# A two-layer graph network on one core: the skip product moved to the last stage, one scatter buffer, rows by broadcast loads

**Profile.** How to read it: one execution, slowest core, us unless ns; L and a number is a source line. 1 busy time by engine, 2 the same in 40 slices (tenths; PEclk the granted TensorE clock), 3 DMA queues, 4 the chain that set the end, 5 groups by cost and what they waited for, 6 DMA issues and landing times. The chain is left out here.

```text
span 6245.3 us, 96817 instructions
## 1 busy us (share of the span) xinstructions
PE 5043.1 (81%) x26820; PEld 2647.9 (42%) x26820; DVE 4287.0 (69%) x5835; ACT 1951.9 (31%) x4254; POOL 3904.4 (63%) x3564
## 2 busy tenths in 40 slices
PE   2349999999999999999999999788868888882000
PEld 1124444444444444444444444367755555551000
DVE  3248888888888888888888888655544444444555
ACT  1012222222222222222222222156644444442444
POOL 3147777777777777777777777400006666665555
PEclk9679999999999999999999999899988898886555
DMA  2321111111111111111111111177752332326998
GB/s 56 126 87 24 23 26 30 25 25 25 25 25 24 23 24 24 24 25 25 25 24 25 24 23 23 23 223 236 229 166 40 42 43 43 43 42 155 254 262 243
DMA packets 365664, 445.60 MB, mean 71 GB/s; under 512 B 207880, under 2 KB 290657, under 8 KB 365410
## 3 DMA queue, kind: packets, MB, share of 16 engines
q1 hardware_dynamic: 151009, 356.85, 18.9%
q0 software_dynamic: 214400, 84.80, 9.5%
HBM read 231.26 MB, written 208.27 MB: 70 GB/s over the span
## 5 line engine op out<-in xcount | busy, mean ns | idle before, releaser
L442 POOL TENSOR_TENSOR pz<-pz 128x500 f32<-128x500 f32 x1200 | 1467.7, 1254 | 736.6 <-DVE pz L672 539.4
L599 PE MATMUL acc<-px,w_dir 128*64 128x500 f32 x5600 | 1647.9, 584 | 0.5 <-DVE px L683 0.5
L683 DVE TENSOR_TENSOR px<-ring,a0T 128x1000 f32<-128x1000 f32 x800 | 947.2, 1194 | 337.0 <-PE ring L588 329.1
L588 PE MATMUL ring<-stk,sel_x 96*64 96x500 bf16 x5600 | 1118.5, 380 | 4.4 <-DVE pz L672 2.5
L607 PE MATMUL acc<-pz,sel_w 128*64 128x500 f32 x2400 | 822.0, 590 | 183.1 <-POOL pz L442 183.1
L683 DVE TENSOR_TENSOR px<-ring,a1T 128x1000 f32<-128x1000 f32 x600 | 714.0, 1197 | 246.4 <-PE ring L588 235.1
L672 DVE TENSOR_TENSOR pz<-ring,a1T 128x1500 f32<-128x1500 f32 x400 | 687.1, 1718 | 93.6 <-PE ring L576 92.8
L599 PEld LDWEIGHTS acc<-px,w_dir 128*64 128x64 f32 x5600 | 512.0, 136 | 456.5 <-issue 247.2
L1295 POOL DMA_INDIRECT xg<-x,idst x200 | 255.2, 1276 | 695.8 <-DMA ef<-in_edge_attr_dram 626.1
L672 DVE TENSOR_TENSOR pz<-ring,x1T 128x1500 f32<-128x1500 f32 x400 | 683.3, 1708 | 0.0
L588 PEld LDWEIGHTS ring<-stk,sel_x 96*64 96x64 bf16 x5600 | 356.8, 109 | 596.8 <-issue 409.7
(11 more groups left out here) (223 smaller groups left out, 7996.5 us busy)
## 6 DMA issues: line engine op xcount, KB each, us to landing
agg<-zero SPq DMA_DIRECT2D x25, 1500.0 KB
agg<-sk SPq DMA_DIRECT2D x50, 672.0 KB
al<-agg SPq DMA_DIRECT2D x50, 672.0 KB
bl<-agg SPq DMA_DIRECT2D x50, 672.0 KB
upd<-zero SPq DMA_DIRECT2D x8, 3906.2 KB
xn<-in_x_dram SPq DMA_DIRECT2D x50, 560.0 KB
un<-upd SPq DMA_DIRECT2D x50, 560.0 KB
x<-x1n SPq DMA_DIRECT2D x50, 560.0 KB
```

Source lines behind the costliest of these rows:

```text
L442: pool.tensor_tensor(p[:, k, :], p[:, k, :], p[:, 3 + k, :], ALU.add).then_inc(pool_done, 1)
L588: m = pe.matmul(to[64 * h:64 * h + 64, i, 0:W], sel[:, at + 64 * h:at + 64 * h + 64], of, start=True, stop=True)
L599: m = pe.matmul(acc0[at, 0:W], w_dir[:, n, :], (px0 if of == "x0" else px1)[:, i, h, :], start=(u in OPENS), stop=(u in CLOSES))
L683: dve.tensor_tensor(to, of[:, :, 0:W], by, ALU.mult).then_inc(op_done, 1)
```

**Old kernel.**

| | whole span |
|---|---|
| PE busy | 5043.1 us (81%) |
| DVE busy | 4287.0 us (69%) |
| POOL busy | 3904.4 us (63%) |
| ACT busy | 1951.9 us (31%) |
| DMA moved | 445.60 MB, mean 71 GB/s |
| al<-agg, bl<-agg, last stage | 50 issues each; a batch pair is 768 KB each |

**Task.**

```python
# layer 0, on edges: messages from x[dst] and edge_attr_4, summed at src, then a full tensor product with x
xj0, xj1 = _split(x[dst])
m0, m1 = _tp(xj0, xj1, e0, e1, wm000, wm011, wm101, wm110)
agg = segment_sum(_merge(m0 + d0, m1 + d1), src, N)
u0, u1 = _tp(x0, x1, a0, a1, wu000, wu011, wu101, wu110)   # a0, a1 = agg; zero where no edge ends
x = _layernorm(x + x + _merge(u0 + ud0, u1 + ud1))          # ud: linear map of x by lu0, lu1
# layer 1
skip_s = s @ W_skip0;  skip_v = einsum('nmi,mk->nki', v, W_skip1)     # s, v: x after layer 0
sh1 = sqrt(3) * edge_attr_3 / norm(edge_attr_3)
w = relu(edge_attr_64 @ W_fc1) @ W_fc2
tp = concat([w0 * xs, w3 * (xv . sh1), (w1 * xs) sh1, w2 * xv, w4 * cross(xv, sh1)])   # xs, xv = (x W_nl)[dst]
agg = segment_sum(tp, src, N) / 32
out = agg @ W_out + skip
x = _layernorm(x + concat([silu(out_s[:, :64]), sigmoid(out_s[:, 64:96]) * out_v]))
```

**Change tried.**

- The skip product (5 transposes, 12 products a batch) leaves the middle stage and is done in the last one, which adds it from PSUM to the loaded sums; its store and the second scatter buffer go. The last stage gets buffers for 8 batches in place of 4.
- In the second edge stage, the odd tile of a pair is summed into the even one where a `src` is in both (`eq` gets two more planes, ScalarE counts, VectorE makes the rows), so the two scatters of a pair go out together and wait for the pair before.
- `src` as rows (`srcT`) and the unit vectors as rows (`unitT`) are written to DRAM once and read back by broadcast loads; the transposes of `idxf`, and the `sel9` products, go.
- In both node stages TensorE runs 4 dummy products (`STIR`) ahead of the transposes of each batch; there are two sets of PSUM banks.
- In the second edge stage the hidden layer (`hidden`, `fc_low`) comes earlier in the order of work.

```diff
+STIR = 4
+def stir(pe, banks, identb, n):
+    for i in range(n):
+        pe.matmul(banks[i % 2][:, 0:512], identb[:, :], identb[:, :].unsqueeze(1).to_broadcast([128, 4, 128]),
+                  start=True, stop=True)
...
 # layer0_edges
+            sp.dma_start(idxrow[0:P, q, :, :].rearrange("p t e -> p (t e)"),
+                         srcT[:, ds(b * W, W)].to_broadcast([P, W])).then_inc(ld_row[q], 16)
...
-            if j == J_IDX:
-                hold(pe, idxf_ready, b + 1)
-                m = turn(bk, lambda t: idxf[0:P, q, t:t + 1].to_broadcast([P, P]), P, ident)
...
 # nodes_middle: n_turned, s_made and store_sk go
+            stir(pe, xbank[q % 2], identb, STIR)
+            turn_chunks(pe, xbank[q % 2], tiles(xn, q), ident).then_inc(xt_ready, 1)
...
 # layer1_edges
+        def load_units(b, q):
+            for k in range(3):
+                sp.dma_start(shT[32 * k:32 * k + 32, q, :, :],
+                             unitT[k:k + 3, ds(b * W, W)].unsqueeze(0).to_broadcast([32, 3, W])).then_inc(ld_sh[q], 16)
...
-            to = t % 2
-            if not (early(b, 1) and t < 2):
-                hold(pool, scat[to], b * 32 + t // 2 * 16)
-            pool.indirect_dma_start(agg[to], bass.IndirectOffsetOnAxis(ap=row[0:P, q, t:t + 1], axis=0),
-                                    osum[0:P, q, t, :], None, compute_op=ALU.add).then_inc(scat[to], 16)
+            if t % 2 == 0 and not (early(b, 1) and t == 0):
+                hold(pool, scat, b * 64 + t * 16)
+            pool.indirect_dma_start(agg, bass.IndirectOffsetOnAxis(ap=row[0:P, q, t:t + 1], axis=0),
+                                    osum[0:P, q, t, :], None, compute_op=ALU.add).then_inc(scat, 16)
...
-            for s in range(3):
-                bk = abk(i, A_SH + s)
-                pe.matmul(bk[0:V3, 0:W], sel9[:, s, :, :].rearrange("p k m -> p (k m)"),
-                          rT[:, :, :].rearrange("p t e -> p (t e)"), start=True, stop=True).then_inc(a_ready, 1)
...
+                pe.matmul(bk[0:P, 0:G], eq[0:P, q, even, :], o[0:P, even, :], start=True, stop=False)
+                pe.matmul(bk[0:P, 0:G], eq[0:P, q, T + h, :], o[0:P, odd, :], start=False, stop=True)
+                m = pe.matmul(bk[0:P, G:2 * G], eq[0:P, q, odd, :], o[0:P, odd, :], start=True, stop=True)
...
 # nodes_last
+            stir(pe, nbank[q % 2], identb, STIR)
+            turn_chunks(pe, nbank[q % 2], tiles(xl, q), ident).then_inc(nt_ready, 1)
...
+            apply_chunks(pe, sbank[q % 2], nT[:, q % 2, :, :], w_skip, V3, s_ready)
...
-            dve.tensor_tensor(tiles(al, q), tiles(al, q), tiles(bl, q), ALU.add).then_inc(added, 1)
+            for h in range(2):
+                a = tiles(al, q)[:, 2 * h:2 * h + 2, :].rearrange("p t f -> p (t f)")
+                dve.wait_ge(s_ready, b * 2 + h + 1)
+                dve.tensor_tensor(a, sbank[q % 2][h][0:P, 0:2 * G], a, ALU.add).then_inc(added, 1)
```

More of the change, by code:

```diff
@@ L341, in _ @@
         sp.dma_start(upd[N:N + P, :], zero[0:P, 0:D]).then_inc(zeroed, 16)
-        for a in agg:
-            sp.dma_start(a[N:N + P, :], zero[0:P, 0:2 * V3]).then_inc(zeroed_agg, 16)
+        sp.dma_start(agg[N:N + P, :], zero[0:P, 0:2 * V3]).then_inc(zeroed_agg, 16)
         for c in range(2):
@@ L710, in prep @@
             act.wait_ge(job_ready, job_no(b, j) + 1)
[L711 to L716, removed]
+            bk = small[j % 2]
+            if j == J_X0:
                 if not first:
@@ L818, in layer0_edges, with sweep_by @@
     ctx.close()
-def sweep4(eng, n, iteration):
-    for b in range(4):
+def sweep_by(eng, n, period, iteration):
+    loops = (n - 2 * period) // period
+    for b in range(period):
         iteration(b, b, n - b)
[L827 to L831, removed]
+    with eng.Fori(0, loops) as i:
+        for q in range(period):
+            iteration(period * i + period + q, q, 2 * period)
+    for b in range(period * (loops + 1), n):
+        iteration(b, b % period, n - b)
 def early(b, n):
@@ L871, in chunk_offsets, with turn_chunks, apply_chunks, copy_chunks @@
     return offsets, at
-def nodes_middle(nc, tools, x_v, upd_v, x1_v, agg_v, NBN, ident, identb, w_lin, w_skip):
+def turn_chunks(pe, banks, tiles, ident):
+    flat = tiles.rearrange("p t f -> p (t f)")
+    for c in range(5):
+        m = pe.transpose(banks[c // 4][:, c % 4 * P:(c % 4 + 1) * P], flat[:, 128 * c:128 * c + 128], ident[0:P, 0:P])
+    return m
+def apply_chunks(pe, banks, chunks, w, n0, done):
+    offsets, _ = chunk_offsets(n0)
+    for n, (c, r0, r1, h, parts) in enumerate(APPLY):
+        lo, hi, _ = result_columns(parts, n0)
+        m = pe.matmul(banks[h][0:P, lo:hi], chunks[r0:r1, c, :], w[r0:r1, offsets[n]:offsets[n] + hi - lo],
+                      start=(n == 0 or h != APPLY[n - 1][3]), stop=True, skip_group_check=True)
+        if n + 1 == len(APPLY) or h != APPLY[n + 1][3]:
+            m.then_inc(done, 1)
+def copy_chunks(act, banks, to, done):
+    act.activation(to[:, 0:4, :], banks[0][:, 0:4 * P].rearrange("p (c e) -> p c e", c=4), ACT.Copy).then_inc(done, 1)
+    act.activation(to[:, 4, :], banks[1][:, 0:P], ACT.Copy).then_inc(done, 1)
+STIR = 4
[3 more added lines that the diff above has]
+                  start=True, stop=True)
+def nodes_middle(nc, tools, x_v, upd_v, x1_v, NBN, ident, identb, w_lin):
     ctx = ExitStack()
     sb, bank, sem = tools(ctx)
-    G = 2 * V3
     assert NBN % 4 == 0 and NBN >= 8
@@ L889, in nodes_middle @@
     mv = sb("mv", [128, 2, T, 2])
-    sd = sb("sd", [128, T])
+    sd = sb("sd", [128, 2, T])
     eps = sb("eps", [128, 1])
-    eps_set = sem("eps_set")
     rs = sb("rs", [128, 2, T])
     off = sb("off", [128, 2, T])
[L896 to L899, removed]
+    xbank = [[bank(f"xbank{d}{i}") for i in range(2)] for d in range(2)]
+    ybank = [[bank(f"ybank{d}{i}") for i in range(2)] for d in range(2)]
     ld = [sem("ldn_even"), sem("ldn_odd")]
@@ L956, in _ @@
-        store_sk(NBN - 2, 2)
+        sweep_by(sp, NBN, 4, iteration)
         for s in range(2):
             sp.wait_ge(st_x[s], NBN // 4 * 32)
-            sp.wait_ge(st_s[s], NBN // 4 * 32)
     @block.tensor
     def _(pe):
[L964 to L977, removed]
@@ L989, in y_made @@
[L989 to L1002, removed]
@@ L1058, in normed @@
                 act.wait_ge(st_x[q // 2], (b - q) * 8)
-                act.wait_ge(nt_ready, b - 3)
-            for t in range(2, T):
+            for t in range(1, T):
                 act.activation(tiles(x1n, q)[:, t, :], y[0:P, q % 2, t, :], ACT.Identity, bias=off[0:P, q % 2, t:t + 1],
@@ L1134, in layer1_edges @@
     rhat = sb("rhat", [128, RE, 3])
-    rparts = sb("rparts", [128, RE, 3, 3], BF16)
+    far = sb("far", [128, NB * 2])
     fc2 = sb("fc2", [128, 2, 4, 128], F32R)
+    half = RE // 2
     with ExitStack() as c1:
-        sb1, _, sem1 = tools(c1)
+        sb1, bank1, sem1 = tools(c1)
         ea3 = sb1("ea3", [128, RE, 3])
@@ L1144, in layer1_edges @@
         inv = sb1("inv", [128, RE])
-        left = sb1("left", [128, RE, 3])
+        unit_t = sb1("unit_t", [128, 2, 3, P])
+        ubank = [bank1(f"ubank{h}") for h in range(2)]
         a_in = sem1("a_in")
@@ L1152, in _ @@
         def _(sp):
-            sp.dma_start(ea3[0:P, :, :].rearrange("p c f -> p (c f)"), ea3_v).then_inc(a_in, 16)
+            copy_rows(sp, lambda rows: ea3[rows, :, :].rearrange("p c f -> p (c f)"), lambda rows: ea3_v[rows, :], a_in)
+            for h in range(2):
+                sp.wait_ge(u_done, h + 1)
+                for r in range(5):
+                    sp.dma_start(unitT[r, h * half * P:(h + 1) * half * P].rearrange("(c e) -> c e", e=P),
+                                 unit_t[0:half, h, r % 3, :]).then_inc(u_out, 16)
+            sp.wait_ge(u_out, 160)
+        @blk.tensor
+        def _(pe):
+            pe.wait_ge(r_steps, 5)
+            for h in range(2):
+                for k in range(3):
+                    m = pe.transpose(ubank[h][0:half, k * P:(k + 1) * P], rhat[0:P, h * half:(h + 1) * half, k], ident[0:P, 0:P])
+                m.then_inc(u_ready, 1)
         @blk.scalar
@@ L1158, in _ @@
             act.activation(nrm[0:P, :], nrm[0:P, :], ACT.Sqrt).then_inc(r_steps, 1)
+            for h in range(2):
+                act.wait_ge(u_ready, h + 1)
+                act.activation(unit_t[0:half, h, :, :].rearrange("p k e -> p (k e)"), ubank[h][0:half, 0:3 * P],
+                               ACT.Copy).then_inc(u_done, 1)
         @blk.vector
         def _(dve):
-            for part in range(2):
-                for j in range(4):
-                    of, n = (fc2a[:, :], 128) if j == 0 else (fc2e[:, j - 1, :, :].rearrange("p k m -> p (k m)"), V3)
-                    if part == 0:
-                        dve.tensor_copy(fc2[:, 0, j, 0:n], of).then_inc(f_steps, 1)
-                    else:
-                        dve.wait_ge(f_steps, 4)
-                        dve.tensor_tensor(fc2[:, 1, j, 0:n], of, fc2[:, 0, j, 0:n], ALU.subtract).then_inc(f_steps, 1)
```

(181 more changed lines are left out.)

381 lines of the change are left out of this document (177 added, 204 removed).

**Outcome.** The edit cost 1.2% of the run time.

The kernel after takes 6325.66 us (median of 4 runs, 6319.31 to 6330.22), the kernel before 6249.69 us (4 runs): a ratio of 1.0124, 95% interval 1.0105 to 1.0144. It is slower by some 76 us.

A forecast was written before the change was run, and what follows sets the result against it. The prediction took the kernel as four stages in a row, each with its own limit, and added their gains: some 30, 190, 140 and 130 us, minus 490 in sum, giving 5765 us, range 5620 to 5920.

The forecast's parts named there:

- The skip product leaves the middle stage: minus 190: Middle node stage, limited by TensorE: skip product, its transposes and a store leave, dummies give a little back; 595 to 405 us.
- Index and unit-row products leave, the hidden layer starts earlier: minus 140: Second edge stage: 1.8 us a batch of products leaves, 0.4 comes, hidden layer earlier; 17 us a batch, 1010 to 870 us.
- The last stage is DMA's, a quarter of its bytes leaves: minus 130: Last node stage: 410 us at DMA's rate with fewer bytes, four engines close to 4 us a tile; taken as 435 us.
- Four transposes less: some 30 us: First edge stage, TensorE busy 988 of 1000 us: index-column transposes go, 0.6 us a batch, some 30 us over 50 batches.
- The strongest way to slower: Both node stages run TensorE at half speed, second edge stage held by scatters: about 6540 us; chance of slower 0.04.

**Why the prediction was wrong.**

The prediction said 5765 us (5620 to 5920), faster; the kernel went from 6250 to 6326 us.

**The main cause** is the order of work in queues that run in order, at two places of the change. In the middle node stage TensorE is given the next pair's transposes, which wait for its load, ahead of the present pair's last product, which frees the buffer for the load after. Before, a load was issued 11 us ahead of its use, and in 500 us of the stage TensorE waited for none; now a load is issued when TensorE has 2.5 us of work left. TensorE waits 5.1 us a pair for a load, and the stage takes 689 us where it took 604. Putting that one product ahead of the wait, and nothing else, took the stage to 527 us and the kernel to 6162 us, 0.988 of the kernel before as measured beside it. In the second edge stage VectorE makes the scatter rows behind the present batch's outputs; GpSimd's scatters, the gathers behind them and TensorE's batch two later all hang on that, and the stage takes 1105 us where it took 1042. Making the rows at the start of VectorE's turn, and nothing else, took it to 1021 us and the kernel to 6242 us, level with before. Mending either place alone took away the whole loss of 76 us; both mended, with the sync engine's stores also moved behind the next load, gave 6018 us.

That TensorE's products start strictly in program order is also in the Trainium skill, "TensorE: Matmul & The Clock Gate", Part 3, "The mechanism". The trace agrees: the delayed product started at 4308.64 us though its input was ready at 4302.3.

**The skip product leaves the middle stage: minus 190.** This step failed. It took TensorE's busy time, subtracted the work that left, and let the rest set the stage. That holds only while loads come ahead of TensorE's need, and the change rewrote that very order: before, TensorE made a batch's transposes and its product in one round; after, it makes the transposes one batch ahead, so the last product of a pair stands behind the wait for the next. The work did leave (529 us busy before, 431 after, dummies included), and the stage grew. With the orders of TensorE and of the stores mended it is 469 us, so 135 of the 190 were there to be had.

**Index and unit-row products leave, the hidden layer starts earlier: minus 140.** This step failed too: the stage grew by 64 us. The products left, and the wait for the hidden layer fell from 66.8 us to nothing in 600 us of the stage, but TensorE's work was not what held it. Already before, the length of a batch was mostly that of a loop through GpSimd's queue (TensorE waited for gathers 22 times in 600 us, some 31 batches): first scatter, last gather, TensorE's start on the gathers' landing, its sums, the next first scatter, 20.0 us in this batch of the kernel before:

```profile
5202.46 2.03 POOL L1305 DMA_INDIRECT agg<-osum,row  x1 [2.15 <-issue]
...
5212.91 1.24 POOL L1295 DMA_INDIRECT xg<-x,idst  x1 [0.31 <-issue]
...
5216.91 1.01 PE L1355 MATMUL abank<-ident,xg 125*64 125x125 f32 x8 [1.60 <-DMA xg<-x,idst]
...
5222.41 2.01 POOL L1305 DMA_INDIRECT agg<-osum,row  x1 [2.04 <-issue]
```

The prediction named pairs that wait for pairs and gave that wait no price: in the kernel after it is 8.8 us a pair (as from 5298.80 to 5307.64 us in the trace), 17.7 us a batch, above the 17 that was forecast. Letting the two pairs of a batch go into separate buffers gave 67 us on top of the early rows. Loading 16 of 500 columns of the unit vectors, with the rows late, gave 20 us; with the rows early these loads meet the scatters more often (18 pairs over 10 us in place of 3), and what they cost there was not tried, nor what holds the remaining 954 us.

**The last stage is DMA's, a quarter of its bytes leaves: minus 130.** Right in kind, half in size: 557 to 495 us. The loads no longer hold it: no engine waits for one from 5900 to 6250 us. By the waits VectorE and ScalarE hold each other up (ScalarE waits 141.8 us for VectorE, VectorE 69.3 us for ScalarE), and a batch takes 4.7 us, where the prediction took the engines' busy times, about 4 us, as if they overlapped almost fully. No run changed that loop, so it is read, not shown.

**Four transposes less: some 30 us** in the first edge stage. Setup and stage together gave 7, but the transposes gave more. From the first scatter of the stage to the last, the kernel before took 3609 us (427.0 to 4036.4) and the kernel after 3588 (441.0 to 4029.0), 21 us less; the first scatter came 14 us later. These are the scatters before and after:

```profile
L431 POOL DMA_INDIRECT upd<-osum,row x200: 1977/2050/2265, 427.0 to 4036.4; - x100
L431 POOL DMA_INDIRECT upd<-osum,row x200: 1978/2051/2271, 441.0 to 4029.0; - x100
```

GpSimd first waits until `upd` is filled with zeros, 209.1 us in place of 193.2, and the bulk of that fill is issued at 204.5 us in place of 188.6. It stands in the sync engine's queue behind the loads of a batch, which now wait 45.7 us for VectorE's `eq`, since the broadcast load overwrites what `eq` reads. So here too an order in a queue ate most of a gain; that is read from the traces, no run changed it.

**The strongest way to slower** was put at the clock of the node stages, should the dummy products not raise it (6540 us). The granted clock of the middle stage did fall, from 0.98 to 0.75, but as a result: after 4.8 us without work the first four dummies took 1.86 us at a granted clock of 0.50, the next four 1.03 us at 1.00, so TensorE goes between its levels of 1.2 and 2.4 GHz within each pair. With the waits shortened by order alone, the same dummies in place, the clock came back to 0.94. Leaving the dummies out altogether shortened the stage by only 42 of the 85 us lost; they stand in the serial chain.

**What to carry to other kernels.**

When a change moves a stage to another lookahead, write down each engine's order of one period and ask of each wait what stands behind it in the same queue: if that frees the buffer which the awaited transfer's successor needs, two buffers work almost as one. When a load gets a new reason to wait, ask what else its queue holds. A stage's time cannot be had from busy times minus what leaves; price the loop that runs through the queues (issue, landing, work, release). A wait attributed to an engine that has nothing to do with it is a hint to look at what finished just before on the others.

**What the runs showed of the hardware that had not been expected.**

Dummy products shortened neither node stage of the kernel after: in the last one they raise the granted clock from 0.80 to 1.00 and the stage stays at 494 us, in the middle one they cost 42 us and the clock is the same (0.75 with them, 0.74 without). With the orders mended they were not left out. And a pair of accumulating scatters, 2 x 125 rows of 768 bytes, that waits for the pair before follows it by 8.8 us (the median of 59 cases of the kernel after, 8.6 at the least), with two gathers issued in between. With the scatter rows made early 18 of 53 took 10.4 to 11.5 us, all 18 with broadcast loads of the unit vectors issued 1.8 to 4.4 us behind the pair before (5208.49 to 5219.97 us, with loads at 5212.10). That the loads slow the scatters is so suggested, not shown: no run had the early rows with these loads cut.
